# Query rows in fp32: one table row and four products per quad where there were three bfloat16 parts and twelve

**Trace summary.** The page is one execution under the profiler, slowest core; times in us unless marked ns, Lnnn a source line. Parts: engine busy times, 40 slices in busy tenths (PEclk is TensorE's granted clock), DMA queues, the critical chain, the costliest instruction groups (busy, mean ns, idle before and its releaser), DMA issues.

```text
span 1301.8 us, 19088 instructions
## 1 busy us (share of the span) xinstructions
PE 938.5 (72%) x5180; PEld 827.1 (64%) x5180; DVE 1002.1 (77%) x1851; ACT 547.3 (42%) x1044; POOL 763.0 (59%) x859
## 2 busy tenths in 40 slices
PE   9924467866778767877787776877677677666777
PEld 4513456765667656766676765767576666666677
DVE  3656678877878778878878788887788788778996
ACT  5624443444434444444444444444444334343322
POOL 0067666666666666666666666666666666666640
PEclk9956555555555555555555555555555555555555
DMA  8976555554655555555654555655555455555410
GB/s 318 379 216 180 168 159 172 157 160 144 166 159 156 148 157 167 157 139 166 174 161 145 146 164 157 182 140 152 162 168 148 136 140 155 146 141 154 131 48 12
DMA packets 121376, 209.26 MB, mean 161 GB/s; under 512 B 22845, under 2 KB 79546, under 8 KB 121166
## 3 DMA queue, kind: packets, MB, share of 16 engines
q0 software_dynamic: 37632, 102.81, 27.8%
q1 hardware_dynamic: 79602, 92.61, 23.8%
q10 hardware_dynamic: 4032, 12.57, 2.5%
HBM read 176.92 MB, written 30.99 MB: 160 GB/s over the span
## 4 chain that ended last, share of the span: by engine, by line
DVE 36%; issue 28%; another core or an unknown queue 16%; PE 14%; ACT 2%; DVEq 2%; DMA 1%; ACTq 0%; POOL 0%; POOLq 0%; SPq 0%
DVE LT L1324 6%; DVE pool L1416 4%; PE pp L1863 4%; DVE av L666 4%; DVE pool L1387 4%; DVE pool L1288 3%; PE pp L572 3%; DVE pool L1310 2%; PE pp L1807 2%; DVE Tt L1300 2%; DVE Yt L1373 2%; DVE ohn L650 2%; PE pp L1846 2%; DVE Mt L1402 2%
## 5 line engine op out<-in xcount | busy, mean ns | idle before, releaser
L1699 POOL DMA_INDIRECT ring<-KVtab,kvi x784 | 745.6, 951 | 491.0 <-issue 207.3
L1807 PE MATMUL pp<-qwin,pool 128*128 128x128 bf16 x2352 | 293.5, 309 | 73.5 <-issue 53.4
L1863 PE MATMUL pp<-ohn,av 128*128 128x32 f32 x1464 | 328.1, 392 | 20.6 <-issue 18.5
L1863 PEld LDWEIGHTS pp<-ohn,av 128*128 128x128 f32 x1464 | 324.4, 328 | 22.1 <-issue 18.7
L1807 PEld LDWEIGHTS pp<-qwin,pool 128*128 128x128 bf16 x2352 | 262.9, 151 | 112.9 <-issue 111.4
L1310 DVE TENSOR_TENSOR pool<-pp,ring 128x512 f32<-128x512 f32 x196 | 133.5, 681 | 81.9 <-remote 67.3
L909 ACT ACTIVATE Et<-pool 120x512 f32<-120x512 f32 (+1 forms) x66 | 41.6, 630 | 293.2 <-DVE pool L1288 160.5
L1884 PE MATMUL pp<-pool,negb 128*128 128x512 bf16 (+1 forms) x84 | 37.3, 444 | 169.2 <-ACT pool L897 107.4
L882 ACT ACTIVATE pool<-rkb,npid 128x512 bf16<-128x512 bf16 x196 | 139.4, 711 | 36.2 <-DMA rkb<-Ktab 18.9
L1846 PEld LDWEIGHTS pp<-sel,pool 120*128 120x128 f32 (+1 forms) x536 | 129.5, 326 | 38.5 <-issue 38.4
L666 DVE TENSOR_TENSOR av<-ring,pp 128x512 f32<-128x512 f32 x183 | 124.2, 679 | 34.2 <-remote 34.0
(11 more groups left out here) (133 smaller groups left out, 969.1 us busy)
## 6 DMA issues: line engine op xcount, KB each, us to landing
rkb<-Ktab SPq DMA_DIRECT2D x196, 128.0 KB
mk<-Mtab SPq DMA_DIRECT2D x201, 100.2 KB
qwin<-Qfast SPq DMA_DIRECT2D x196, 96.0 KB
KVtab<-pool SPq DMA_DIRECT2D x25, 640.0 KB, 6.3
ring<-KVtab,kvi POOLq DMA_INDIRECT x784
Qfast<-pool ACTq DMA_DIRECT2D x21, 480.0 KB
Qfast<-ring SPq DMA_DIRECT2D x4, 480.0 KB
xs<-in_x_b SPq DMA_DIRECT2D x5, 320.0 KB
```

What stands on the lines that cost most here:

```text
L1699: e.indirect_dma_start(kv[:, home(m), j, :], None, KV, bass.IndirectOffsetOnAxis(kvi[:, 4 * q + j:4 * q + j + 1], 0)).then_inc(kv_in[m % 6 ...
L1807: last = e.matmul(pp[2 + m % 2][:, j * C:(j + 1) * C], ohr[:, m % OR, j * C:(j + 1) * C], qwin[:, m % 3, k * C:(k + 1) * C], start=(k == 0 ...
L1863: last = e.matmul(sums_at(f)[:, 0:n], weighed_at(f)[:, j, :], hot_at(f)[:, j, 0:n], start=(j == 0), stop=(j == 3))
```

**Timings so far.**

| what | value |
|---|---|
| median of three runs | 1296.82 us |
| span of the profiled execution, first to last instruction | 1301.8 us |
| busy: PE, DVE | 938.5 us (72%), 1002.1 us (77%) |
| busy: ACT, POOL | 547.3 us (42%), 763.0 us (59%) |
| moved by DMA | 209.26 MB, 161 GB/s |

**Computes.**

```
for r in range(5):                      # edge types
    q = x[dst] @ W_Q[r];  k = x[src] @ W_K[r];  v = x[src] @ W_V[r]
    logits = (q * k).sum(-1) / 4 + attn_bias[r]
    # only edges of type r; softmax per type over the edges into one target
    attn = exp(logits - segment_max(logits, dst)) / (segment_sum(exp, dst) + 1e-12)
    out += segment_sum(attn * v, dst)
h = layernorm(out @ W_o.T + b_o + x) * gamma + beta
return layernorm(x + h)
```

**Change tried.** The query table holds fp32 rows (`Qfast` with 128 columns in place of 3 x 128 in bfloat16). The window and the one-hot are fp32, so `queries` has four products a quad. Nothing has to be cut into parts: `make_q` has two turns a block, in the first and fourth of the seven steps (`HALVES`), with one cut each, and DVE's early queries are the two copies. The one-hot ring has three places in place of four, `negb` and the separate region for the late blocks' features go, and those features take the room of `stc` and `xqT`.

```
-OR = 4
+OR = 3
+HALVES = {0: 0, 3: 1}
...
-        QF = nc.dram_tensor("Qfast", [NB * 640, 3 * C], BF16).ap()
+        QF = nc.dram_tensor("Qfast", [NB * 640, C], F32).ap()
...
-        ohr = room.take([OR, 4 * C], BF16)
+        ohr = room.take([OR, 4 * C])
...
-        qwin = sb("qwin", [128, 3, 3 * C], BF16)
+        qwin = sb("qwin", [128, 3, C])
...
             def load_x(n):
                 if n >= 2:
-                    e.wait_ge(qsum, 6 * (n - 2) + 4)
+                    e.wait_ge(qsum, 2 * (n - 2) + 2)
...
             def take_q(s):
                 n, turn = divmod(s, QSTEPS)
-                if turn < 6 and n < len(LATER_Q):
-                    half, part = divmod(turn, 3)
+                if turn in HALVES and n < len(LATER_Q):
+                    half = HALVES[turn]
                     r0, r1 = (0, 4) if half == 0 else (4, R)
-                    e.wait_ge(qsum, 6 * n + turn + 1)
+                    e.wait_ge(qsum, 2 * n + half + 1)
...
-                    e.activation(stc[:, r0:r1, part, :], parts(pp[1][:, 0:(r1 - r0) * C]), ACT.Copy).then_inc(qcut, 1)
-                    if turn == 5:
+                    e.activation(stc[:, r0:r1, :], parts(pp[1][:, 0:(r1 - r0) * C]), ACT.Copy).then_inc(qcut, 1)
+                    if half == 1:
...
             def early_queries(n):
                 e.wait_ge(q_lift, n + 1)
-                e.tensor_copy(eqs[:, 0:4, :], parts(pp[6 + n % 2][:, :])).then_inc(vset, 1)
+                e.tensor_copy(eqb[:, n, 0:4, :], parts(pp[6 + n % 2][:, :])).then_inc(vset, 1)
                 e.wait_ge(q4_lift, n + 1)
-                e.tensor_copy(eqs[:, 4, :], pp[5 - n % 2][:, 0:C]).then_inc(vset, 1)
-                e.wait_ge(vset, VSET[f"eb {n}"])
-                e.tensor_copy(eqb[:, n, :, 0, :], eqs[:, :, :]).then_inc(vset, 1)
...
+                e.tensor_copy(eqb[:, n, 4, :], pp[5 - n % 2][:, 0:C]).then_inc(vset, 1)
...
                 for j in range(4):
-                    for k in range(3):
-                        last = e.matmul(pp[2 + m % 2][:, j * C:(j + 1) * C], ohr[:, m % OR, j * C:(j + 1) * C],
-                                        qwin[:, m % 3, k * C:(k + 1) * C], start=(k == 0), stop=(k == 2))
+                    last = e.matmul(pp[2 + m % 2][:, j * C:(j + 1) * C], ohr[:, m % OR, j * C:(j + 1) * C],
+                                    qwin[:, m % 3, :], start=True, stop=True)
                 last.then_inc(q_expanded, 1)
...
-            def make_q(n, turn):
-                half, part = divmod(turn, 3)
+            def make_q(n, half):
...
-                if part == 0:
+                if half == 0:
                     e.wait_ge(xq_in[n % 2], 16 * (n // 2 + 1))
...
-                else:
-                    e.matmul(parts(P), negb[:, :], stc[:, r0:r1, part - 1, :], start=False, stop=True,
-                             skip_group_check=True).then_inc(qsum, 1)
+                e.matmul(pp[1][:, 0:(r1 - r0) * C], xqT[:, n % 2, :], wq[:, r0:r1, :].rearrange("p r c -> p (r c)"),
+                         start=True, stop=True).then_inc(qsum, 1)
```

More of the change, by code:

```diff
@@ L37 @@
 PF = 3
-POOL = 12000
+POOL = 12160
 COUNT = 21
@@ L171 @@
     ("npid", 1), ("one", 1), ("eps", 1), ("tiny", 1), ("LX", 1), ("clamp", 1), ("aggT", 1), ("beb2", 1), ("ohp", FREE_HOT - EARLY_HOT),
[4 rows of a table removed]
+    ("eq0 0", 1), ("eb 0", 1),
+    ("eq0 1", 1), ("eb 1", 1),
+    ("eq0 2", 1), ("eb 2", 1),
+    ("eq0 3", 1), ("eb 3", 1)])
 def steps_of(bound):
@@ L419, in build @@
         ones = temp.take([1])
-        eqb = temp.take([len(FIRST_Q), R, 3, C], BF16)
+        eqb = temp.take([len(FIRST_Q), R, C])
         assert temp.off <= (KR - 1) * 8 * C + 8 * C
-        late = Region(W.rearrange("p k r c -> p (k r c)"))
-        eqs = late.take([R, C])
-        eqr = late.take([R, C])
         room = Region(ring[:, :])
@@ L472, in build @@
         room = Region(pool[:, :])
-        ohr = room.take([OR, 4 * C], BF16)
+        ohr = room.take([OR, 4 * C])
         ab = room.take([4 * C], BF16)
         prod = room.take([4 * C])
-        x_late = room.ap[:, room.off:room.off + (NB - LATE) * C].rearrange("p (o c) -> p o c", c=C)
-        stc = room.take([R, 3, C], BF16)
+        stc = room.take([R, C])
         Fb = room.take([RING], parts=GH)
@@ L657, in weighed_at, with late_features @@
             return av[:, f % AR, :].rearrange("p (j c) -> p j c", j=4)
+        def late_features(o):
+            return stc[:, o - LATE, :] if o - LATE < R else xqT[:, 0, :]
         def kept_weights(i):
@@ L708, in early_made @@
         def early_made(e):
-            e.wait_ge(vset, VSET["el 3"])
+            e.wait_ge(vset, VSET["eb 3"])
         def queries_stored(e):
@@ L1709, in gpsimd_fast @@
             for o in range(LATE, NB):
[L1710 removed]
+                e.tensor_tensor(late_features(o), xs[:, plan.order[o], :], beb2[:, :], ALU.add).then_inc(late_x, 1)
             for f in BY_POOL[3:]:
@@ L1870, in project @@
                          stop=True).then_inc(projected, 1)
-            def make_q(n, turn):
-                half, part = divmod(turn, 3)
+            def make_q(n, half):
                 r0, r1 = (0, 4) if half == 0 else (4, R)
-                P = pp[1][:, 0:(r1 - r0) * C]
-                if n or turn:
-                    e.wait_ge(qcut, 6 * n + turn)
-                if part == 0:
+                if n or half:
+                    e.wait_ge(qcut, 2 * n + half)
+                if half == 0:
                     e.wait_ge(xq_in[n % 2], 16 * (n // 2 + 1))
-                    e.matmul(P, xqT[:, n % 2, :], wq[:, r0:r1, :].rearrange("p r c -> p (r c)"), start=True,
-                             stop=True).then_inc(qsum, 1)
-                else:
-                    e.matmul(parts(P), negb[:, :], stc[:, r0:r1, part - 1, :], start=False, stop=True,
-                             skip_group_check=True).then_inc(qsum, 1)
+                e.matmul(pp[1][:, 0:(r1 - r0) * C], xqT[:, n % 2, :], wq[:, r0:r1, :].rearrange("p r c -> p (r c)"),
+                         start=True, stop=True).then_inc(qsum, 1)
             e.wait_ge(k_packed, NB)
@@ L1903, in tensor_fast @@
                 n, part = divmod(s, QSTEPS)
-                if part < 6 and n < len(LATER_Q):
-                    make_q(n, part)
+                if part in HALVES and n < len(LATER_Q):
+                    make_q(n, HALVES[part])
                 if s in plan.turn:
@@ L1909, in tensor_fast @@
                     back(i)
-            e.wait_ge(qcut, 6 * len(LATER_Q))
+            e.wait_ge(qcut, 2 * len(LATER_Q))
             collect(181)
```

22 lines of the change are left out of this document (6 added, 16 removed), and 4 rows, old and new, of the table VSET.

**Estimate beforehand.** No engine is full; a loop through several engines, GpSimd's gather bursts waiting on TensorE's query products, was taken as the bound. Start -1.5 and loop +1 us gave -0.5, forecast 1296.3 us, range 1266 to 1326.

**Effect.** Faster: a run takes 0.61% less time than it did.

The changed kernel took 1287.87 us (median of five, 1284.94 to 1292.23), the kernel before beside it 1296.15 (1294.86 to 1297.39): a ratio of 0.9939, 95% interval 0.9922 to 0.9957. That is 8 us faster, inside the stated range, and outside the "no change" in which the forecast of 1296.3 lay.

What follows compares the result with a forecast made beforehand.

Steps and rivals of the forecast that it cites:

- A loop locked to bursts of gathers: Main case: GpSimd gathers two quads, then waits, 12.0 us a period, unchanged by the edit; chance 0.60, range 1288 to 1304.
- the sum: Whole kernel: start -1.5 us and loop +1 give -0.5 us, carried to the median of the runs, 1296.3 us.
- the other removal: Making of later queries: 84 subtracting products and two thirds of 126 cuts go, costed at nothing.
- faster by more: Case inside the unchanged loop pace: time falls by more than the 2.6 us a measurement can tell; chance 0.15.
- The experiment made by the kernel itself: Loop after about 950 us, without making later queries: same pace as before, 0.667 against 0.670 gathers a microsecond.
- The wait before a restart: GpSimd after eight gathers: some 2.4 us waiting for q_expanded, TensorE's count of finished query products, once in 12 us.
- The query products: TensorE, line 1807: four fp32 products take 1.70 us for 1.25, 0.45 us more a quad (upper end 0.87).
- Weight loads stay hidden: TensorE, line 1807: longer fp32 weight loads cost nothing; the rival, loads in the open, 1435 us halfway, had chance 0.02.
- Products as the gate: Slower rival: gathers restart late on TensorE's query products, about 1326 us if a third do, 1384 if all; chance 0.15.
- DMA at nothing: Query windows shrink from 96 to 64 KB and block stores from 480 to 320 KB; counted as no gain.
- The one-hot at nothing: ScalarE writes it in fp32, between -0.09 us and nothing a quad, hidden; ring of three in place of four counted nothing.
- The start: VectorE drops sixteen early operations of 0.82 us, 13.2 us; gain 0 to 2.7 us, taken as 1.5.

Runs made afterwards that it cites:

- eight bfloat16 products: The kernel before with eight bfloat16 query products a quad in place of twelve, the third part loaded but left out of the sum: ratio 0.9931 to the kernel before.
- the 320 fewer of the later queries: The kernel before with only the first of 21 later blocks cut into three parts, subtracting products and four of six cuts left out for the others: ratio 0.9981.
- the kernel with four bfloat16 products: The kernel before with four bfloat16 query products a quad, second and third parts loaded but left out of the sum: ratio 0.9883 to the kernel before.

**Why the prediction was right, and where not.**

- **A loop locked to bursts of gathers** was right in form, and wrong in that its period was fixed. The step that failed is the sum, which prices each part by its busy time and has no term for an instruction as such: it puts the loop at +1 us, with the query products only as longer ones and the other removal "at nothing". 1941 instructions less, at 4.6 ns, are 8.9 us, and 7.4 to 7.9 were measured; the 1568 fewer of eight bfloat16 products gave 9.0, the 320 fewer of the later queries 2.5.
- **The range** held by its width. It runs over 60 us and takes in no change; the forecast's own terms give 0.5 us of the 8, and "faster by more" within the locked pace had a chance of 0.15. That the time fell inside is luck as far as the mechanism goes.
- **The experiment made by the kernel itself** misled, since it was too weak for what was read from it. The trace of before has 3615 instructions of all engines in the 230 us and 154 gathers of the earlier trace rows, 3157 in the 210 us and 140 gathers after it, 93.9 and 90.2 a quad; at 4.6 ns the difference is 0.017 us of 6.0, and a table that counts 140 gathers can't show less than one of them, 0.7%. The change takes out ten a quad (1941 / 196).
- **The wait before a restart** was read as one for `q_expanded`, and it isn't. TensorE in the kernel before, around the restart at 732.27 of the earlier trace rows:

```profile
725.05 1.49 PE L1807 MATMUL pp<-qwin,pool 128*128 128x128 bf16 x12
727.09 2.22 PE L1863 MATMUL pp<-ohn,av 128*128 128x32 f32 x8 [0.55 <-issue]
732.57 0.61 PE L1884 MATMUL pp<-pool,negb 128*128 128x512 bf16 x1 [3.25 <-issue]
732.97 1.49 PE L1807 MATMUL pp<-qwin,pool 128*128 128x128 bf16 x12
```

  No group of query products ends between 726.5 and the restart, so the count had its value for 5.7 us. In 92 of 95 such waits (0.9 us or more, ahead of a quad from 15 on) the product that the gate names had ended before GpSimd's last gather did, 6.0 us before the restart in the median, and the ring had been free for 4.6 us or more. What GpSimd waits for there is nothing that the code names.
- **The query products**: +0.60 us a quad (1.85 - 1.25), between the bounds of 0.45 and 0.87, nearer to the lower one. That they are hidden was right: the idle piece before a restart shrank by 1.6 us (3.09 to 1.46), and the kernel with eight bfloat16 products, busy 140 us less on TensorE, is no faster than the 1568 instructions explain by more than 1.8 us. Weight loads stay hidden: their mean is 318 ns for 151, yet an instruction takes 0.231 us, 0.018 more than in the transposing group. The Trainium skill's rule ("TensorE: Matmul & The Clock Gate", "Weight-path perf modes — Fast Weight Load (FWL) and DoubleRow") fits the longer loads; whether they reach the product it does not say, and here they hardly do.
- **Products as the gate**: its sign appeared (26 restarts put down to a query product for 9) without its price. The sign was none: of 90 waits in the changed kernel one ended within 0.3 us of the product that the gate names. Where several engines start again together, the last record before it is no cause.
- **DMA at nothing**: right, 0.9998 with a third of the window's bytes left out.
- **The one-hot at nothing**: line 885 takes 722 ns for 721. With the smaller ring the query products' weight loads do wait for it, 13.4 us in all (the line of 1794 above); whether that costs time no run shows.
- **The start**: 1.5 us were counted. Putting the early operations back changed nothing (0.9939).
- **TensorE's busy share**: 76% forecast, 78% measured (1000.9 us for 989); the products' 0.60 us a quad in place of 0.45 would be 29 us of it, more than the whole 12.

Open stays why an instruction costs time in this loop. Instructions of SyncE cost as much as TensorE's, and the median of all waits moves, which points to something that the engines share and that works against the gathers; that is argued, not shown. The stall grows with the gathers ahead of it: in the kernel with four bfloat16 products it is 2.0 us in the median behind eight and 2.7 behind twelve. Each instruction is loaded, executed and, in these executions, recorded, and no run told these three apart. Against loading speaks that a load of instructions (a DMA packet of 8 or 16 KB) was under way in only 15 of the 95 waits before and 11 of the 90 after.

**What to carry to other kernels.**

Where engines stop together behind bursts of gathers, count instructions before busy time: here 1% of the time was 2800 of them, on TensorE or on SyncE, and query products in fewer, longer instructions were nearly free at 1.5 times the time (1.85 us for 1.25). Check what a "natural experiment" in a trace could have resolved before resting on it. And a wait that is named in the code need not be what the engine waits for: look when its condition was met, and when a gate is loosened, look which one holds next.

**What the runs showed of the hardware.**

- An instruction of TensorE cost about 4.6 ns in this loop, and a fulfilled wait on SyncE as much.
- With the gathers let four quads further ahead the loop was 10% slower (1.1009): GpSimd then filled the ring of 15 quads, while TensorE, in the middle of a group of products without waits, started an instruction only every 0.7 us.
- Behind bursts of gathers GpSimd stood still for nothing that the code names, 2.0 us in the median behind eight and 2.7 behind twelve (four bfloat16 products).
- Half as many columns again in the query products raised TensorE's granted clock from 0.554 to 0.692 in the mean, and its busy time stayed (1007.8 us for 1012.3).
